# Order of small jobs in self attention, and of loads and jobs in the passage to cross attention

**Profiler page.** The page is one execution under the profiler, slowest core; times in us unless marked ns, Lnnn a source line. Parts: engine busy times, 40 slices in busy tenths (PEclk is TensorE's granted clock), DMA queues, the critical chain, the costliest instruction groups (busy, mean ns, idle before and its releaser), DMA issues.

```text
span 1714.8 us, 23505 instructions
## 1 busy us (share of the span) xinstructions
PE 1535.1 (90%) x6690; PEld 668.9 (39%) x6690; DVE 1016.9 (59%) x1993; ACT 881.2 (51%) x1157; POOL 493.8 (29%) x881
## 2 busy tenths in 40 slices
PE   4599898989899999958989899999998799999999
PEld 2223323232323333323333334333343266676766
DVE  3287777677877778766767677777766220122220
ACT  1177777677777777723546465655665400213121
POOL 5340605060515144234352443625421000000000
PEclk9599999999999999977999899999999999999999
DMA  4422404040404041042334323334230367000000
GB/s 157 107 73 41 106 5 107 5 105 4 106 3 107 5 117 37 26 112 72 97 92 121 91 78 105 108 81 129 55 112 22 113 170 193 17 24 12 24 12 25
DMA packets 100853, 127.61 MB, mean 74 GB/s; under 512 B 10358, under 2 KB 86838, under 8 KB 99478
## 3 DMA queue, kind: packets, MB, share of 16 engines
q1 hardware_dynamic: 96924, 118.68, 25.2%
q10 hardware_dynamic: 3840, 7.87, 1.8%
HBM read 91.46 MB, written 35.05 MB: 74 GB/s over the span
## 4 chain that ended last, share of the span: by engine, by line
PE 68%; DVE 13%; issue 7%; ACT 5%; DMA 2%; POOL 2%; SPq 1%; DVEq 0%; ACTq 0%; POOLq 0%
PE psum L611 10%; PE psum L744 7%; PE psum L928 7%; PE psum L919 6%; PE psum L718 5%; PE psum L730 4%; PE psum L708 4%; DVE SS L1428 4%; PE psum L866 3%; PE psum L582 3%; PE psum L873 3%; DVE mx L1559 3%; PE psum L695 3%; PE psum L594 3%; PE psum L601 3%
## 5 line engine op out<-in xcount | busy, mean ns | idle before, releaser
L1428 DVE SCALAR_TENSOR_TENSOR SS<-psum,cs,G 128x512 f32<-128x512 f32 x512 | 358.0, 744 | 150.7 <-ACT G L960 126.7
L1559 DVE TENSOR_REDUCE mx<-psum 128x1 f32<-128x512 f32 x480 | 312.8, 688 | 141.3 <-PE psum L718 137.8
L1050 ACT ACTIVATE PP<-psum 128x1024 f32<-128x1024 f32 x256 | 257.6, 1023 | 175.8 <-PE psum L730 168.2
L611 PE MATMUL psum<-PP,v 128*64 128x512 f32 x1024 | 282.8, 631 | 4.2 <-ACT PP L966 3.8
L966 ACT ACTIVATE PP<-SS 128x1024 f32<-128x1024 f32 x256 | 269.6, 1053 | 31.9 <-DVE SS L1428 30.9
L960 ACT ACTIVATE G<-psum,cs 128x512 f32<-128x512 f32 x256 | 176.0, 687 | 152.3 <-PE psum L601 140.7
L718 PE MATMUL psum<-heads 96*128 96x512 bf16 x480 | 172.7, 390 | 16.5 <-DVE mx L1559 12.7
L730 PE MATMUL psum<-heads 99*128 99x512 bf16 x508 | 155.6, 389 | 17.2 <-issue 17.0
L744 PE MATMUL psum<-PP,vx 128*32 128x512 f32 x1024 | 140.1, 620 | 4.7 <-ACT PP L1050 4.7
L1125 ACT ACTIVATE heads<-psum 128x512 f32<-128x512 f32 x64 | 38.2, 597 | 160.5 <-PE psum L919 160.5
L718 PEld LDWEIGHTS psum<-heads 96*128 96x128 bf16 x480 | 46.9, 98 | 185.7 <-DVE mx L1559 141.7
(11 more groups left out here) (199 smaller groups left out, 1949.1 us busy)
## 6 DMA issues: line engine op xcount, KB each, us to landing
scr_xk<-part SPq DMA_DIRECT2D x96, 128.0 KB
heads<-scr_xk SPq DMA_DIRECT2D x32, 384.0 KB, 4.2
sq<-scr_n SPq DMA_DIRECT2D x32, 256.0 KB
heads<-scr_q SPq DMA_DIRECT2D x64, 128.0 KB, 4.2
heads<-scr_k SPq DMA_DIRECT2D x64, 128.0 KB, 4.5
v<-in_mask SPq DMA_DIRECT2D x8, 1024.0 KB, 5.1
scr_k<-part SPq DMA_DIRECT2D x48, 128.0 KB
scr_xq<-part SPq DMA_DIRECT2D x48, 128.0 KB
```

The costliest lines, as they stand in the source:

```text
L611: last = nc.tensor.matmul(ACC[64 * half:64 * half + 64], v1[:, par, kb, h], PP[:, kb // 2, 2 * (kb % 2) + half], start=(kb == 0), stop=(kb ...
L1050: nc.scalar.activation(PP[:, kb % 2, 2 * p:2 * p + 2], psum[:, 2 * p:2 * p + 2], ACT.Exp, scale=float(XD) ** -0.5).then_inc(xexp_done, 1)
L1428: vec.scalar_tensor_tensor(SS[:, kb % 2, half], PAIR[kb % 2][half][:], cs[:, half, h:h + 1], G[:, kb % 2], ALU.mult, (ALU.add, ALU.subtrac ...
L1559: vec.tensor_reduce(mx[:, i % NB, 4 * g + i // NB:4 * g + i // NB + 1], MAXB[i % 2], AX.X, ALU.max, negate=True).then_inc(m_done, 1)
```

**Old kernel.**

| | before |
|---|---|
| median of 3 runs | 1716.61 us (1712.75 to 1717.61) |
| the profiled execution: its own time, its span | 1716.59 us, 1714.8 us |
| TensorE matmul busy (PE) | 1535.1 us, 90% |
| VectorE busy (DVE) | 1016.9 us, 59% |
| ScalarE busy (ACT) | 881.2 us, 51% |
| GpSimd busy (POOL) | 493.8 us, 29% |
| TensorE busy from 424 to 508 us, one batch of self attention | 76.74 of 84.00 us |
| granted TensorE clock, 756 to 798 us (the passage) | 0.62 |

**Reference program.**

```python
# self attention: 8 heads, each with two score maps, 2 x 16 columns per head
q1, q2 = q[:, :, 0], q[:, :, 1]; k1, k2 = k[:, :, 0], k[:, :, 1]
L1 = einsum('bhnd,bhmd->bhnm', l2norm(q1), l2norm(k1)) * cos_scale
L2 = einsum('bhnd,bhmd->bhnm', l2norm(q2), l2norm(k2)) * cos_scale
G = tanh(delta_gain * (L1 - L2))
attn = softmax(L1 + G) - lambda_full * softmax(L2 - G)
y = einsum('bhnm,bhmd->bhnd', attn, v)
y = y * rsqrt(mean(y * y, -1) + eps) * subln_weight * 0.5
x = x + y @ Wo.T + bo
# cross attention: 16 heads of 16 columns, masked softmax over the context
scores = where(mask == 0, -1e9, einsum('bhqd,bhkd->bhqk', Q, K) / 4)
x = x + (softmax(scores) @ V) @ w_o.T
# MLP with weights composed of 32 chosen low-rank primitives
x = x + gelu(layernorm(x) @ W1) @ W2
```

**Change tried.**

- Seven of the eight "head" jobs move one slot later; "v", "yT", "o", "xT" and "q" take other slots, among them most of those that the heads leave.
- The sums of squares of one batch are one job of four products, with one evacuation of 128 partitions, where they were two jobs of two; a batch has 21 jobs, no longer 22, so the count for each bank is kept by itself.
- The cross jobs in the last self batch (`AHEAD_SLOTS`) start one to three slots earlier.
- In the passage the K rows of the first group no longer stand behind the queries of the third group in the queue; TensorE starts the last self jobs after fewer maxima tiles, and does xT and q of the second cross batch among the tiles; VectorE sums the second mask before the second group's tiles.

```diff
 SELF_JOBS = (
-    (0, "ss", 0), (1, "ss", 1), (2, "head", 7), (4, "v", 0), (6, "head", 0), (8, "v", 1), (10, "head", 1),
-    (14, "head", 2), (15, "yT", 0), (16, "yT", 1), (18, "head", 3), (19, "o", 0), (20, "o", 1), (21, "xT", 0),
-    (22, "head", 4), (23, "xT", 1), (25, "q", 0), (26, "head", 5), (27, "q", 1), (28, "k", 0), (29, "k", 1),
-    (30, "head", 6))
+    (1, "ss", 0), (2, "v", 0), (3, "head", 7), (6, "v", 1), (7, "head", 0), (11, "head", 1), (13, "yT", 0), (14, "yT", 1),
+    (15, "head", 2), (17, "o", 0), (18, "o", 1), (19, "head", 3), (21, "xT", 0), (22, "xT", 1), (23, "head", 4),
+    (25, "q", 0), (26, "q", 1), (27, "head", 5), (28, "k", 0), (29, "k", 1), (30, "head", 6))
...
 SELF_LAST = (
-    (2, "head", 7), (6, "head", 0), (10, "head", 1), (12, "yT", 0), (13, "yT", 1), (15, "head", 2), (18, "head", 3),
-    (20, "o", 0), (22, "o", 1), (24, "head", 4), (27, "head", 5), (30, "head", 6))
+    (3, "head", 7), (7, "head", 0), (11, "head", 1), (13, "yT", 0), (14, "yT", 1), (16, "head", 2), (19, "head", 3),
+    (21, "o", 0), (23, "o", 1), (25, "head", 4), (27, "head", 5), (30, "head", 6))
...
-AHEAD_SLOTS = {1: 0, 3: 1, 5: 2, 7: 3, 11: 4, 17: 5, 19: 6, 21: 7, 23: 8, 28: 9}
+AHEAD_SLOTS = {0: 0, 2: 1, 6: 2, 8: 3, 12: 4, 15: 5, 17: 6, 18: 7, 20: 8, 28: 9}
...
+            sp.wait_ge(xheads_ready, 2 * 48)
+            sp.wait_ge(l_ps, 2 * B * TILES)
+            read_keys(0)
+            sp.wait_ge(mask_read, 1)
+            load_mask(1)
+            sp.wait_ge(xheads_ready, 2 * 48 + 16)
+            read_keys(1)
+            sp.dma_start(kx[XK:XK + 3], scr_one).then_inc(ones_loaded, 16)
+            sp.wait_ge(xheads_ready, 2 * 48 + 32)
             sp.wait_ge(xscr_written[1], 144)
             read_queries(2)
-            sp.wait_ge(xheads_ready, 3 * 48)
-            sp.wait_ge(l_ps, 2 * B * TILES)
-            read_keys(0)
-            sp.dma_start(kx[XK:XK + 3], scr_one).then_inc(ones_loaded, 16)
-            sp.wait_ge(mask_read, 1)
-            load_mask(1)
-            sp.wait_ge(xheads_ready, 3 * 48 + 16)
-            read_keys(1)
-            sp.wait_ge(xheads_ready, 3 * 48 + 32)
             read_keys(2)
...
                 elif kind == "ss":
-                    for j in (2 * i, 2 * i + 1):
+                    for j in range(4):
                         last = nc.tensor.matmul(o[32 * j:32 * j + 32], gather16, sq[:, j], start=True, stop=True)
...
                 for i in range(16):
                     first_max_tile(1, i, masked)
-                    if i == 5:
+                    if i == 1:
                         behind_job("yT", 0)
                         behind_job("yT", 1)
-                    elif i == 8:
+                    elif i == 3:
                         behind_job("o", 0)
+                    elif i == 5:
+                        behind_job("o", 1)
+                    elif i == 7:
+                        ahead_job("xT", 0, 1)
+                        ahead_job("xT", 1, 1)
                     elif i == 11:
-                        behind_job("o", 1)
-                ahead_job("xT", 0, 1)
-                ahead_job("xT", 1, 1)
-                ahead_job("q", 0, 1)
-                ahead_job("count", 0, 0)
+                        ahead_job("q", 0, 1)
+                        ahead_job("count", 0, 0)
...
-                    if others and t == 14:
+                    if others and t == 13:
                         cross_normalise(0)
-                    if others and t == 20:
+                    if others and t == 16:
                         cross_statistics(1)
...
-            for i in range(6):
-                first_max_tile(1, i)
             find_masked(1)
             for half in range(2):
                 sum_masked(1, half)
             count_masked(1)
-            for i in range(6, 10):
+            for i in range(4):
                 first_max_tile(1, i)
             evacuate_job(behind.of["o", 0], B - 1, 1)
-            for i in range(10, 13):
+            for i in range(4, 6):
                 first_max_tile(1, i)
             evacuate_job(behind.of["o", 1], B - 1, 1)
             cross_normalise(1)
-            for i in range(13, 16):
+            for i in range(6, 12):
                 first_max_tile(1, i)
             finish_cross("count", 0, 0, in_ahead("count", 0, 0))
+            for i in range(12, 16):
+                first_max_tile(1, i)
```

More of the change, by code:

```diff
@@ L56 @@
 SELF_JOBS = (
[3 rows of a table removed]
-    (30, "head", 6))
[3 rows of a table added]
 SELF_AHEAD = (
-    (0, "xT", 0), (1, "xT", 1), (2, "q", 0), (3, "q", 1), (4, "k", 0), (5, "k", 1), (6, "ss", 0), (7, "ss", 1),
-    (8, "v", 0), (9, "v", 1))
+    (0, "xT", 0), (1, "xT", 1), (2, "q", 0), (3, "q", 1), (4, "k", 0), (5, "k", 1), (6, "ss", 0), (8, "v", 0),
+    (9, "v", 1))
 SELF_LAST = (
-    (2, "head", 7), (6, "head", 0), (10, "head", 1), (12, "yT", 0), (13, "yT", 1), (15, "head", 2), (18, "head", 3),
-    (20, "o", 0), (22, "o", 1), (24, "head", 4), (27, "head", 5), (30, "head", 6))
+    (3, "head", 7), (7, "head", 0), (11, "head", 1), (13, "yT", 0), (14, "yT", 1), (16, "head", 2), (19, "head", 3),
+    (21, "o", 0), (23, "o", 1), (25, "head", 4), (27, "head", 5), (30, "head", 6))
 AFTER_NEXT, NEXT = {"xT", "q", "k"}, {"ss", "v"}
@@ L75, in __init__ @@
     def __init__(self, listed, used, keep=lambda kind, n: True, banks=2):
-        self.slot, self.of, self.used = {}, {}, list(used)
+        self.slot, self.of, self.used, self.each_bank = {}, {}, list(used), [0, 0]
         for i, (slot, kind, n) in enumerate(listed):
@@ L80, in __init__ @@
                 self.used[k] = self.used[k] + 1
+                self.each_bank[k] += 1
                 self.of[kind, n] = self.slot[slot] = (kind, n, k, self.used[k])
@@ L144, in schedule @@
     first = Jobs(SELF_JOBS, second.used, lambda kind, n: (kind, n) not in BEFORE)
-    each = len(SELF_JOBS) // 2
+    each = Jobs(SELF_JOBS, (0, 0)).each_bank
     def middle(b):
-        return Jobs(SELF_JOBS, [u + (b - 1) * each for u in first.used])
+        return Jobs(SELF_JOBS, [u + (b - 1) * n for u, n in zip(first.used, each)])
     sixth = Jobs(SELF_JOBS, middle(B - 3).used, lambda kind, n: kind not in AFTER_NEXT)
@@ L345, in spread_norms @@
             def spread_norms(n, jobs):
-                k, count = jobs.of["ss", 1][2:]
+                k, count = jobs.of["ss", 0][2:]
                 sp.wait_ge(job_read[k], 1 + count)
@@ L566, in self_job @@
                 elif kind == "ss":
-                    pe.wait_ge(sq_ready, at(n, 4, 2 * i + 2))
+                    pe.wait_ge(sq_ready, at(n, 4, 4))
                 elif kind == "head":
@@ L811, in cross_start @@
                     pe.wait_ge(mnext_ready, 1)
-                pe.wait_ge(xheads_ready, 3 * 48 + 16)
+                pe.wait_ge(xheads_ready, 2 * 48 + 16)
                 for i in range(16):
@@ L817, in cross_start @@
                 ahead_job("mxT", -1, 0)
-                pe.wait_ge(xheads_ready, 3 * 48 + 32)
+                pe.wait_ge(xheads_ready, 2 * 48 + 32)
                 for i in range(16):
                     first_max_tile(1, i, masked)
-                    if i == 5:
+                    if i == 1:
                         behind_job("yT", 0)
                         behind_job("yT", 1)
-                    elif i == 8:
+                    elif i == 3:
                         behind_job("o", 0)
-                    elif i == 11:
-                        behind_job("o", 1)
-                ahead_job("xT", 0, 1)
-                ahead_job("xT", 1, 1)
-                ahead_job("q", 0, 1)
-                ahead_job("count", 0, 0)
+                    elif i == 5:
[3 more added lines that the diff above has]
+                        ahead_job("xT", 1, 1)
+                    elif i == 11:
+                        ahead_job("q", 0, 1)
+                        ahead_job("count", 0, 0)
                 pe.wait_ge(m_done, FREE + 32)
@@ L1440, in evacuate_job @@
                 elif kind == "ss":
-                    r = slice(64 * i, 64 * i + 64)
-                    if i == 0 and (not isinstance(n, int) or n):
+                    if not isinstance(n, int) or n:
                         dve.wait_ge(norm_written, at(n, 64, 0))
-                    vec.tensor_scalar(norm[r], JOB[k][r], COS_EPS ** 2, HAT ** -2, ALU.max, ALU.mult
+                    vec.tensor_scalar(norm, JOB[k], COS_EPS ** 2, HAT ** -2, ALU.max, ALU.mult
                                       ).then_inc(job_read[k], 1)
```

**Predicted.** The prediction took TensorE to carry self attention's chain, busy about 77 of each batch's 84 us. It summed 1716.6 - 18 - 7 - 14 = 1677 us, and forecast 1682 us for side waits, range 1663 to 1702 us.

**Outcome.** Run time went down by 1.7%.

The kernel after takes 1686.63 us (median of 4 runs, 1682.20 to 1689.94), the kernel before beside it 1714.86 us: the ratio is 0.9833, with a 95% interval of 0.9802 to 0.9863. That is 28 us saved, with an uncertainty of some 5 us. The profiled execution is the fastest of the four: 1682.2 us, a span of 1680.4 us, so that the difference of the two traces, 34.4 us, is larger than that of the medians.

A forecast was written before the change was run, and what follows sets the result against it.

The forecast's parts named there:

- side waits: Whole kernel: waits expected to return part of the summed gains, so the forecast was 1682 us where the sum gave 1677.
- the end of the passage: Passage, 43 us until cross scores begin: xT and q placed among the maxima, mask sums first, end some 7 us sooner.
- The head transposes one slot later: Self attention: 60% of 38.9 us of waits for acc and xs vanish, 23 us, less 5 us new waits: 18 us.
- half of TensorE's idle time: Self attention: idle time ahead of the head products' transposes, 39.4 us, 33.4 us of it waits for ScalarE's copy of acc.
- fillers of the freed slots: Self attention: v, yT, o, xT and q fill the freed slots for six heads of eight, where the wait vanishes.
- the argument for late copies: Self attention: the acc copy stands behind ScalarE's other work, once a copy of v; one slot later it is long made.
- The sums of squares in one job of four products: Self attention and first batches: one job of four saves 0.98 us a batch, 7 us in all.
- TensorE's wait for K rows in the passage: Passage: 8.2 us wait; K rows no longer queue behind the third group's queries, parts come three slots earlier: 7 us gained.
- The way to the other side: Self attention: if tanh remains TensorE's wait, 64 transposes of 0.66 us add; other gains halved, about 1735 us; slower: chance 0.07.

**Why the prediction was right, and where two of its steps were not.**

The forecast was 1682 us in a range of 1663 to 1702 us, and the kernel took 1686.6 us. The main cause of the gain is not the one forecast: half of it, 13.9 us of 28.2 us, comes from four small jobs of the output projection in other slots. With all jobs of the middle batches in their old slots, the single job of sums of squares and the new passage kept, the kernel took 1700.9 us; with the two transposes ahead of the output projection (yT) and the two output projections (o) alone moved from slots 15, 16, 19 and 20 to 13, 15, 17 and 19 it took 1687.0 us. By the ratios to the kernel before this is 12.7 us, with an uncertainty of some 4 us. That the total came so near the forecast is in part luck: this gain stands where another was credited, and the 5 us set aside for side waits about cover what the end of the passage fell short.

- **The head transposes one slot later (18 us credited): the step that failed.** The prediction took the 39.4 us that TensorE waited ahead of these transposes, and said that most of it would vanish once the transposes came a slot later with another job in their old place. (It called this half of TensorE's idle time, which is low: from 424 to 508 us it is 4.7 us of 7.3 us.) That wait did vanish, to 1.0 us. But with each transpose put back in its old slot, in exchange with the job that had filled it, the kernel took 1685.9 us, no more than the whole change. The wait is for ScalarE, which copies the products and then computes the next tanh; take away the consumer of the copy, and TensorE waits for the tanh instead: the waits ahead of the score differences rose from 1.3 to 16.5 us, and to 45.4 us in a kernel with the freed slots empty. No run has the transposes late with yT and o in the freed slots only and none of them ahead, so what the later place would bring by itself is open.
- **What made the gain of that size instead.** A job whose inputs are ready, put into the slot just ahead of the wait, runs while ScalarE copies. With yT and o moved alone, the waits ahead of the transposes of heads 2 and 3 fell from 1.21 and 0.97 us to nothing in the batch read, VectorE's lag behind its normalisation cost 0.51 us, no longer 1.45 us, and all listed waits over some six batches fell by 14.1 us, as the median did; 9.5 us of that were waits for ScalarE's copy. The prediction had put these jobs to account only as fillers of the freed slots.
- **v's jobs**, whose copy stands right ahead of the copy of the products on ScalarE, were part of the argument for late copies. Moving them alone gave 1702.0 us beside 1700.9 us: nothing.
- **The sums of squares in one job of four products, no longer two of two (7 us credited).** Right: with two jobs again the kernel took 6.5 us more, and the one job of four products takes 1.00 us in the chain of waits, as one of two did (0.98 us). The Trainium skill, "TensorE: Matmul & The Clock Gate", section "Part 3: Packing small matmuls — row/col tiling", says that products in different column tiles of the array run concurrently; the trace agrees, with 1.00 us for four products of 32 columns.
- **TensorE's wait for K rows in the passage (7 us credited).** Right in size in the trace: 8.2 us went to nothing. The prediction named two reasons, the new order in the queue and the earlier parts. Either is nearly enough: with the old order the wait was 0.54 us, with the old slots 1.84 us, and neither kernel was measurably slower (1686.2 and 1688.9 us).
- **The end of the passage, with xT and q of the second cross batch among the maxima (7 us credited).** Mis-sized: from the first maxima to the first cross scores it is 40.3 us after and 43.3 us before, 3.1 us less. The projection q takes 3.43 us there, at a granted clock of 0.50, and holds the last four maxima, so the chain still runs through it. That this is why the rest of the 7 us did not come is read from the chain; no run tests it.
- **The way to the other side**, the tanh as TensorE's next wait, is what happened to the transposes' share. It cost the credited gain, not more, so the kernel did not become slower. The sum given for it does not come out of its terms: 64 transposes of 0.66 us are 42 us, and on 1716.6 us less half of the other 21 us that makes about 1748 us, not 1735 us.

By the medians, the kernel with all old slots is 13.7 us faster than the kernel before beside it, by the single job of sums of squares and the passage, and moving yT and o adds 13.9 us: 27.6 us of the 28.2 us. With 6.5 us for the sums of squares this leaves some 7 us for the passage, where the traces show 11.3 us; with the latter the terms add up to 31.7 us, between the 28.2 us of the medians and the 34.4 us of the two spans. What is left for the transposes' slots is within the uncertainty: five batches were 4 us shorter in the one trace, and the medians show nothing.

**What to carry to other kernels.**

A wait that the profile shows ahead of one instruction belongs to its producer: here, moving the consumer away handed most of the wait to the next instructions that need the same engine, so count the waits of all groups of the stretch before and after. What shortened the time was work with its inputs ready, placed just ahead of the wait, and the test for it is to move that work alone. Where a change has several reasons for one gain, undo each by itself; here either of two edits removed nearly the whole wait for K rows.

**What the runs showed of the hardware.**

A wait of under 2 us can be followed by a stretch at about half of the full clock, which costs about as much again. In the kernel after, slot 10 has no small job; TensorE in order of time:

```profile
423.48 0.39 PE L601 MATMUL psum<-heads 128*128 128x512 f16 x1 [1.76 <-ACT G L962]
423.80 1.97 PE L611 MATMUL psum<-PP,v 128*64 128x512 f32 x4
425.70 0.61 PE L624 MATMUL psum<-heads 64*128 64x512 f16 x2
426.24 1.54 PE L611 MATMUL psum<-PP,v 128*64 128x512 f32 x4
```

The same kernel by stretches: us, then the busy time of PE, PEld, DVE, ACT and POOL with counts, the granted clock (PEclk), DMA share, GB/s:

```profile
417.00:423.80 6.80, 5.04 (x25) 1.46 (x23) 6.70 (x17) 5.57 (x8) 5.57 (x17) 1.00 0.33 111
423.80:427.70 3.90, 3.90 (x11) 0.69 (x10) 3.42 (x6) 2.58 (x3) 2.61 (x14) 0.56 0.25 95
427.70:440.00 12.30, 12.03 (x60) 3.93 (x58) 9.23 (x17) 10.61 (x16) 11.54 (x12) 1.00 0.17 53
```

After the 1.76 us of waiting the value product took 1.97 us, where it takes 1.08 us elsewhere, and the granted clock of that stretch was 0.56, nearly all of it at the lower of the two levels (1.2 GHz). By an estimate, 3.90 us at 0.56 lose 1.7 us. It does not follow every wait: in the same trace the same wait of 1.76 us at 179 us was followed by a value product of 1.08 us, and the granted clock was 1.00 from 179 to 184 us. The Trainium skill, "TensorE: Matmul & The Clock Gate", section "Part 1: The HAM clock gate (the "warmup" mystery)", lists two states in its table, with effective clocks of 1.2 and 2.4 GHz; the trace agrees nearly, with 1.97 and 1.08 us for the same value product, a factor of 1.8.
